# An adaptive-layernorm block with 32 experts: weights transposed on the host instead of on the chip

**Profile.** The page is one execution under the profiler, slowest core; times in us unless marked ns, Lnnn a source line. Parts: engine busy times, 40 slices in busy tenths (PEclk is TensorE's granted clock), DMA queues, the critical chain, the costliest instruction groups (busy, mean ns, idle before and its releaser), DMA issues.

```text
span 403.4 us, 8119 instructions
## 1 busy us (share of the span) xinstructions
PE 254.7 (63%) x2223; PEld 211.8 (52%) x2224; DVE 281.5 (70%) x655; ACT 186.1 (46%) x333; POOL 210.3 (52%) x253
## 2 busy tenths in 40 slices
PE   1875977878313656899999999985799930000000
PEld 0474966767212535788898888874588820000000
DVE  2797798988778875667777777754567978544444
ACT  4053666677590624556666656652356521111110
POOL 1002444555400038888888777865000777777771
PEclk9969899999756555999999999999899975555555
DMA  6936698897240003556666666689955334444442
GB/s 235 361 105 189 203 245 233 237 248 197 68 130 0 1 13 93 157 170 201 191 200 182 199 185 186 188 116 118 173 171 171 93 98 137 143 126 128 125 130 65
DMA packets 53158, 62.61 MB, mean 155 GB/s; under 512 B 5722, under 2 KB 46732, under 8 KB 53140
## 3 DMA queue, kind: packets, MB, share of 16 engines
q1 hardware_dynamic: 44976, 39.78, 32.3%
q0 software_dynamic: 7680, 20.98, 22.9%
q10 hardware_dynamic: 484, 1.63, 1.1%
HBM read 45.55 MB, written 16.82 MB: 155 GB/s over the span
## 4 chain that ended last, share of the span: by engine, by line
PE 26%; DMA 11%; POOL 11%; issue 5%; DVE 4%; ACT 1%; DVEq 0%; ACTq 0%; SPq 0%; POOLq 0%
PE bank L1316 13%; POOL wgu L535 11%; DMA expert_out_dram<-mix_room 7%; PE bank L1298 6%; PE bank L1288 5%; DMA wgu<-expert_out_dram,slot_of 3%; PE bank L1306 2%; DVE wgu L1076 2%; DMA nat<-hidden_dram,col 1%; DVE mix_room L1023 1%; ACT wgu L694 1%; DVE wgu L1079 1%; DVE mix_room L1046 0%; DVEq L1076 0%; POOL nat L520 0%
## 5 line engine op out<-in xcount | busy, mean ns | idle before, releaser
L520 POOL DMA_INDIRECT nat<-hidden_dram,col x96 | 95.0, 989 | 23.9 <-issue 22.1
L535 POOL DMA_INDIRECT wgu<-expert_out_dram,slot_of x64 | 63.8, 997 | 50.7 <-DMA expert_out_dram<-mix_room 31.5
L1316 PE MATMUL bank<-wgu,bc 128*128 x672 | 86.8, 281 | 0.0
L1316 PEld LDWEIGHTS bank<-wgu,bc 128*128 128x128 f16 x672 | 67.8, 101 | 8.8
L677 ACT ACTIVATE bc<-bank 128x1024 f16<-128x1024 f16 x56 | 57.0, 1018 | 10.7 <-PE bank L1288 10.7
L1298 PE MATMUL bank<-wdn,wmod_s 128*128 x336 | 46.9, 276 | 10.0 <-DVE wmod_s L1038 9.9
L1046 DVE TENSOR_SCALAR mix_room<-bank 128x512 f32<-128x512 f32 x56 | 38.7, 691 | 14.8 <-PE bank L1316 11.1
L683 ACT ACTIVATE mix_room<-mix_room 128x256 f32<-128x256 f32 x56 | 23.3, 417 | 54.7 <-DVE mix_room L1046 54.0
L1288 PE MATMUL bank<-ident,nat 128*128 128x128 f16 x448 | 36.0, 226 | 13.4 <-DMA nat<-hidden_dram,col 9.2
L1076 DVE SCALAR_TENSOR_TENSOR wgu<-wgu,weight 128x256 f32<-128x256 f32 x48 | 23.3, 486 | 29.3 <-ACT wgu L694 24.0
L1023 DVE COPY mix_room<-bank 128x512 f32<-128x512 f32 x48 | 32.9, 685 | 12.9 <-DMA expert_out_dram<-mix_room 11.2
(11 more groups left out here) (174 smaller groups left out, 439.5 us busy)
## 6 DMA issues: line engine op xcount, KB each, us to landing
expert_out_dram<-mix_room SPq DMA_DIRECT2D x48, 256.0 KB
nat<-in_L_ffn_gate_w_dram SPq DMA_DIRECT2D x16, 256.0 KB, 4.0
nat<-in_L_ffn_up_w_dram SPq DMA_DIRECT2D x16, 256.0 KB, 4.1
nat<-in_L_ffn_down_w_dram SPq DMA_DIRECT2D x32, 128.0 KB, 4.3
xs<-in_L_attn_x_dram SPq DMA_DIRECT2D x4, 512.0 KB, 11.2
bc<-mod_rows_dram SPq DMA_DIRECT2D x16, 128.0 KB, 4.2
bc<-mod_rows_dram SPq DMA_DIRECT2D x8, 256.0 KB, 5.4
hidden_dram<-h SPq DMA_DIRECT2D x8, 256.0 KB, 5.0
```

The source lines that it names most:

```text
L520: pool.indirect_dma_start(xg[:, place, g, :], None, hid_dram, bass.IndirectOffsetOnAxis(ap=col[:, place, g:g + 1], axis=0))\
L535: pool.indirect_dma_start(yg[:, t % CU, k, :], None, y_dram, bass.IndirectOffsetOnAxis(ap=slot_of[:, t, k:k + 1], axis=0))\
L1316: ins = pe.matmul(bank[2 + slot][:, g * 2 * I:(g + 1) * 2 * I], xT[:, slot, g, a * C + c, :], w[:, c, m, :], start=(n == 0), stop=(n == 3 ...
```

**Old kernel.**

| what | value |
|---|---|
| median of three runs | 405.58 us |
| span of the profiled execution | 403.4 us |
| TensorE matmuls, busy | 254.7 us (63%) |
| VectorE, busy | 281.5 us (70%) |
| ScalarE, busy | 186.1 us (46%) |
| GpSimd, busy | 210.3 us (52%) |
| DMA packets | 53,158, of 62.61 MB |
| of these under 2 KB | 46,732 |
| 52 to 62 us: TensorE, VectorE, GpSimd busy | 7.93, 9.46, 5.00 us |
| 52 to 62 us: granted clock, DMA share | 1.00, 0.90 |
| 102 to 122 us: TensorE busy, granted clock | 3.54 us, 0.72 then 0.50 |

**Computes.**

```python
mod = (silu(c) @ wmod).reshape(8, 6, 1, 256)      # sa, ca, ga, sb, cb, gb; |ga|, |gb| at least 0.25
h = layernorm(x) * (1 + ca) + sa
seg = h @ W_in.T
state_t = d * state_(t-1) + (1 - d) * seg_t        # d = sigmoid(decay), over the 256 tokens
x = x + ga * (state @ W_out.T + bias)
h = layernorm(x) * (1 + cb) + sb                   # then, per token
score = sqrt(softplus(h @ router_w.T))             # the four best of score + expert_bias
ffn(h, g, u, w) = (silu(clip(h @ g.T)) * clip(h @ u.T)) @ w.T
x = x + gb * (sum of p_e * ffn(h, gate_e, up_e, down_e) + ffn(h, shared))
```

**Modification.** The host lays out every weight already transposed: for each expert one row per partition that holds gate, up and down, 768 fp32 values (`WN`), in one array with the shared expert. A pair is then one transfer, its fp16 halves are made straight from `nat`, and no weight goes through TensorE or PSUM. `wgu` and `wdn` become views of one tile `wall`. The conditioning vector, the decay, the router and attention weights, and x and the output are also laid out by the host with the partition first, so the small transposes at the start fall away too. The factor 1 - d is put on W_out instead of W_in.

```diff
-        wgu = sb("wgu", [P, E + 1, C, 2, 2 * I], fp16)
-        wdn = sb("wdn", [P, E + 1, 2, D], fp16)
+        wall = sb("wall", [P, E + 1, 2, WN], fp16)
+        wgu = wall[:, :, :, 0:C * 2 * I].rearrange("p e h (c n) -> p e h c n", c=C)
+        wdn = wall[:, :, :, C * 2 * I:WN]
...
             def load_pair(pair, slot):
-                e = ds(2 * pair, 2)
-                sp.dma_start(nat[:, slot, 0, :, :], gate_w[e, :, :].rearrange("e i d -> i e d"))\
-                  .then_inc(nat_ld[slot], 16)
-                sp.dma_start(nat[:, slot, 1, :, :], up_w[e, :, :].rearrange("e i d -> i e d"))\
-                  .then_inc(nat_ld[slot], 16)
-                for j in range(2):
-                    sp.dma_start(nat[:, slot, 2, j, :].rearrange("p (r i) -> p r i", i=I),
-                                 down_w[ds(2 * pair + j, 1), :, :].rearrange("e (r p) i -> p (e r) i", p=P))\
-                      .then_inc(nat_ld[slot], 16)
+                sp.dma_start(nat[:, slot, :, :], w_all[:, ds(2 * pair, 2), :]).then_inc(nat_ld[slot], 16)
...
-                sp.wait_ge(pair_ps, UNITS * s + 3)
-                load_pair(PPB * (s + 1), 0)
+                sp.wait_ge(pair_hi, PPB * s + h + 1)
+                sp.wait_ge(pair_lo, PPB * s + h + 1)
+                load_pair(PPB * (s + 1) + h, h)
...
             def hi_half(s, u):
-                act.wait_ge(pair_ps, UNITS * s + u + 1)
-                w, j = pair_weights(s, u)
-                act.activation(w[:, :, 0, :], bank[5 + j][:, :].rearrange("p (c n) -> p c n", c=2),
-                               ACT.Copy, scale=SPLIT).then_inc(pair_hi, 1)
+                act.wait_ge(nat_ld[u], 16 * s + 16)
+                act.activation(pair_weights(s, u, 0), nat[:, u, :, :], ACT.Copy, scale=SPLIT).then_inc(pair_hi, 1)
...
             def lo_half(s, u):
-                dve.wait_ge(pair_hi, UNITS * s + u + 1)
-                w, j = pair_weights(s, u)
-                dve.scalar_tensor_tensor(w[:, :, 1, :], bank[5 + j][:, :].rearrange("p (c n) -> p c n", c=2),
-                                         SPLIT, w[:, :, 0, :], ALU.mult, ALU.subtract).then_inc(pair_lo, 1)
+                dve.wait_ge(pair_hi, PPB * s + u + 1)
+                dve.scalar_tensor_tensor(pair_weights(s, u, 1), nat[:, u, :, :], SPLIT, pair_weights(s, u, 0),
+                                         ALU.mult, ALU.subtract).then_inc(pair_lo, 1)
...
                 if batch(s):
-                    transposes(s, (0, 1))
...
-                    transposes(s, (2,))
...
-                    transposes(s, range(3, UNITS - 1))
```

More of the change, by code:

```diff
@@ L45, in at_least, with adaln_block @@
     engine.wait_ge(semaphore, value)
[L48 to L51, removed]
+def adaln_block(nc, x_t, w_attn, decay, bias, router_w, expert_bias, w_all, cond, wmod, out_t,
+                B, S, D, E, I):
     K = 4
@@ L64, in adaln_block @@
     NR = 5
+    WN = C * 2 * I + D
     PAIRS = E // 2
@@ L71, in adaln_block @@
     CU = 8
-    x_t = x.rearrange("b s d -> (b s) d").rearrange("(t p) d -> p t d", p=P)
-    out_t = out.rearrange("b s d -> (b s) d").rearrange("(t p) d -> p t d", p=P)
     mod_dram = nc.dram_tensor("mod_rows_dram", (B, NR * D), fp32, kind="Internal").ap()
@@ L113, in adaln_block @@
         wmod_s = sb("wmod_s", [P, C, NM * D], fp32)
-        c_s = sb("c_s", [B, D], fp32)
         cT = sb("cT", [P, C, B], fp32)
@@ L120, in adaln_block @@
         modT = sb("modT", [P, 2 * C, B], fp32)
-        dec = sb("dec", [C, P], fp32)
         keep = sb("keep", [P, C], fp32)
         omk = sb("omk", [P, C], fp32)
-        wa_n = sb("wa_n", [P, 2, C, D], fp32)
-        wa_k = sb("wa_k", [P, C, D], fp32)
         wa_T = sb("wa_T", [P, 2, C, D], fp32)
-        rt_n = sb("rt_n", [E, D], fp32)
+        rt_n = sb("rt_n", [P, C, E], fp32)
         rt_T = sb("rt_T", [P, C, 2, E], fp16)
-        nat = sb("nat", [P, 2, 3, 2, D], fp32)
-        nat_sh = sb("nat_sh", [P, 3, D], fp32)
+        nat = sb("nat", [P, 2, 2, WN], fp32)
+        nat_sh = sb("nat_sh", [P, WN], fp32)
         stats = sb("stats", [P, 2, 6], fp32)
@@ L181, in adaln_block @@
         tile_token = [hot_room(r.bitcast(fp16), RT)
-                      for r in (mix_room[:, 5, :], nat_sh[:, :, :].rearrange("p a d -> p (a d)"))]
+                      for r in (mix_room[:, 5, :], nat_sh[:, :])]
         col = sb("col", [P, STEPS, G], i32)
-        nat_rows = nat[:, :, :, :, :].rearrange("p a b c d -> p (a b c) d")
+        nat_rows = nat[:, :, :, :].rearrange("p a b (c d) -> p (a b c) d", d=D)
         xg = nat_rows[:, 0:U, :].rearrange("p u n -> p (u n)").bitcast(fp16)\
@@ L196, in adaln_block @@
         hid = mix_room[:, 5, :].rearrange("p (u g n) -> p u g n", u=2, g=G)
-        free = wgu[:, 0:E, :, :, :].rearrange("p e c h n -> p (e c h n)").bitcast(fp32)\
+        free = wall[:, 0:E, :, :].rearrange("p e h n -> p (e h n)").bitcast(fp32)\
             .rearrange("p (r d) -> p r d", d=D)
@@ L214, in adaln_block @@
         consts2 = sem("consts2")
-        c_act, cT_ps, cT_ok, mod_ps, rows_ok, modT_ps, modT_ok, keep_ok, rows_stored = (
-            sem(n) for n in ("c_act", "cT_ps", "cT_ok", "mod_ps", "rows_ok", "modT_ps", "modT_ok",
+        c_act, mod_ps, rows_ok, modT_ps, modT_ok, keep_ok, rows_stored = (
+            sem(n) for n in ("c_act", "mod_ps", "rows_ok", "modT_ps", "modT_ok",
                              "keep_ok", "rows_stored"))
         dve_step = sem("dve_step")
-        w_ps, wa_ok, w_hi, w_lo = (sem(n) for n in ("w_ps", "wa_ok", "w_hi", "w_lo"))
-        dec_ps, gates_step = sem("dec_ps"), sem("gates_step")
+        wa_ok, w_hi, w_lo = (sem(n) for n in ("wa_ok", "w_hi", "w_lo"))
+        gates_step = sem("gates_step")
         ln1_var, ln1_sd, ln1_stat = (sem(n) for n in ("ln1_var", "ln1_sd", "ln1_stat"))
         nat_ld = [sem(f"nat_ld{n}") for n in range(2)]
-        pair_ps, pair_hi, pair_lo = sem("pair_ps"), sem("pair_hi"), sem("pair_lo")
+        pair_hi, pair_lo = sem("pair_hi"), sem("pair_lo")
         xh_ok, xhT_ps, hT_ok, proj_ps, state_ok, attn_ps = (
@@ L289, in adaln_block, with pair_weights @@
         SCORED = (slice(0, SPLIT_AT), slice(SPLIT_AT, NT))
[L291 to L296, removed]
+        def pair_weights(s, u, half):
+            return wall[:, ds(2 * (PPB * s + u), 2), half:half + 1, :].rearrange("p e h n -> p e (h n)")
         def rows_of(b):
@@ L341, in _ @@
         def _(sp):
-            sp.dma_start(c_s[:, :], cond).then_inc(ld_cond, 16)
+            sp.dma_start(cT[:, :, :], cond).then_inc(ld_cond, 16)
             def load_x(n):
@@ L348, in _, with next_pair @@
             load_x(0)
[L349 to L350 removed]
+            sp.dma_start(wa_T[:, :, :, :], w_attn).then_inc(ld_attn, 16)
             for n in range(1, XL):
                 load_x(n)
[L353 to L356, removed]
+            sp.dma_start(nat_sh[:, :], w_all[:, E, :]).then_inc(ld_shared, 16)
             def load_pair(pair, slot):
[L359 to L367 removed]
+                sp.dma_start(nat[:, slot, :, :], w_all[:, ds(2 * pair, 2), :]).then_inc(nat_ld[slot], 16)
             for h in range(2):
                 load_pair(h, h)
[L371 to L374 removed]
+            def next_pair(s, h):
+                sp.wait_ge(pair_hi, PPB * s + h + 1)
+                sp.wait_ge(pair_lo, PPB * s + h + 1)
+                load_pair(PPB * (s + 1) + h, h)
             sp.wait_ge(rows_ok, 1)
             sp.dma_start(mod_dram, rows[:, :, :].rearrange("b r d -> b (r d)")).then_inc(rows_stored, 16)
[L379 removed]
+            next_pair(0, 0)
             sp.wait_ge(rows_stored, 16)
@@ L397, in body @@
                     if not (isinstance(s, int) and s == 0):
-                        next_first_pair(s)
+                        next_pair(s, 0)
                     sp.wait_ge(xb_ok, s + 1)
@@ L411, in body @@
                     for h in range(1, PPB):
-                        sp.wait_ge(pair_ps, UNITS * s + 3 * h + 3)
-                        load_pair(PPB * (s + 1) + h, h)
+                        next_pair(s, h)
                 if batch(s - 2):
@@ L541, in _ @@
         def _(act):
-            act.dma_start(dec[:, :], decay.rearrange("(c p) -> c p", p=P)).then_inc(ld_decay, 16)
-            act.dma_start(wmod_s[:, :, :], wmod.rearrange("(c p) n -> p c n", p=P)).then_inc(ld_wmod, 16)
+            act.dma_start(keep[:, :], decay).then_inc(ld_decay, 16)
+            act.dma_start(wmod_s[:, :, :], wmod).then_inc(ld_wmod, 16)
             act.dma_start(bias8[:, :], bias.rearrange("(a d) -> a d", a=1).to_broadcast([B, D])).then_inc(ld_small, 16)
@@ L548, in _ @@
             act.wait_ge(ld_cond, 16)
-            act.activation(c_s[:, :], c_s[:, :], ACT.Silu).then_inc(c_act, 1)
+            act.activation(cT[:, :, :], cT[:, :, :], ACT.Silu).then_inc(c_act, 1)
             act.wait_ge(ld_decay, 16)
-            act.activation(dec[:, :], dec[:, :], ACT.Sigmoid).then_inc(keep_ok, 1)
+            act.activation(keep[:, :], keep[:, :], ACT.Sigmoid).then_inc(keep_ok, 1)
```

(128 more changed lines are left out.)

17 lines of the change are left out of this document (6 added, 11 removed).

**Forecast.** VectorE was taken to set the pace while expert weights are prepared. Steady batches were to come out even and the start to gain 1.3 + 1.5 + 1.0 - 0.7 = 3.1 us, giving 402.5 us, range 396 to 409.

**Effect.** New time over old: 1.0129, so slower.

The changed kernel took 410.17 us in the median (409.01 to 411.06, four runs), beside 404.63 us for the kernel before (402.55 to 405.94): ratio 1.0129, 95% interval 1.0085 to 1.0173. It is slower by 5.5 us. Run once more beside the experiments it took 408.11 us against 400.87 us, ratio 1.0191 (1.0135 to 1.0247). The experiments are compared in that second setting; their kernels before ran at 400.8 to 400.9 us. Why both kernels ran 2 to 4 us faster there is not shown; the one profile of the kernel before is from the first setting.

The account below looks back on a forecast made before the run.

Parts of the forecast that it names:

- VectorE's busy time per batch stays even: Expert weight preparation: merged subtractions give VectorE 0.55 us a batch, and waits beside GpSimd take back 0.5 to 0.6.
- The steady batches come out even: Steady batches of the mixer: VectorE's 0.55 us gain is cancelled by the GpSimd charge, so no net change.
- The meeting with GpSimd: Both low halves now read SBUF and are disturbed by GpSimd: 0.5 to 0.6 us a batch, about one half wait.
- A gain of 3.1 us at the start: Start of the kernel: 1.3 + 1.5 + 1.0 - 0.7 us, the whole forecast gain.
- 1.3 us for the projection: Start: hT is complete at 24.5 us but the projection starts at 25.8, behind transposes; 1.3 us gained.
- 1.5 for the weights: Start: TensorE waits 4.0 us for a pair of weights; one issue instead of four lands it about 1.5 us earlier.
- 1.0 for the statistics: Start: earlier statistics and fewer small evictions may give 1 us.
- 0.7 for overlap: Start: 0.7 us taken off the summed gains for overlap with other waits.
- The strongest way to the other side: Six steady batches: both low halves wait 1.3 us each for GpSimd, about 415 us; slower by over 0.5% had chance 0.22.
- TensorE more often at the lower of its two clocks: A less busy TensorE could drop from 2.4 to 1.2 GHz and lengthen the projection chain; no size or separate chance.

**Why the prediction was wrong.**

The prediction said faster by about 3 us, 402.5 us with a range of 396 to 409. The kernel before took 404.63 us. The kernel took 410.17 us, 5.5 us slower, outside the range.

**The main cause.** Making the fp16 halves straight from SBUF put two waits into the steady loop of the mixer, and a batch went from 9.93 to 11.27 us; with what came behind the last of these batches, the mixer ended 9.0 us later. The larger: a staging slot is now free when VectorE has made its low half, no longer when TensorE has transposed it, and SyncE, which works in order, held the small loads of modulation rows (and a store) behind that. With only the order of those issues altered, the changed kernel went from 408.1 to 402.5 us; GpSimd's wait for rows fell from 18.4 to 10.3 us in 40 us (13.7 in the kernel before), and to nothing ahead of its first addition, where it had been 15.7. The smaller: the low half now reads two SBUF operands and takes turns with GpSimd's operations. With one operand taken from PSUM at the same place and waits, in a kernel that leaves out the low halves' values, the time went to 404.0 us and the low half from a mean of 1.97 us (42 to 102 us) to 1.75 us. With both alterations it took 398.5 us, below the 400.9 us of the kernel before in that setting, so these two costs, 9.6 us together, are more than the whole loss of 7.2 us there. Whether the length of the merged low half, one operation of 1,536 elements that gives its slot back only at its end, is a part of the first cost was not run.

**VectorE's busy time per batch stays even: right.** Six low halves of 0.67 us became two; the prediction gave back 0.55 us a batch for that and charged about as much for meeting GpSimd. Busy time per batch was 9.1 us before and 9.0 us after. The two low halves took 3.85 us of that (prediction: 3.5 and 0.5 to 0.6 on top). That the total comes out so even is in part luck: the residual addition, which already met GpSimd in the kernel before, fell from 1.30 to 0.97 us in the mean, and other operations grew. An undisturbed low half of 1,536 elements took 1.75 us, the figure predicted.

**"The steady batches come out even": the step that failed.** The sum put the steady batches at nothing, and they cost 1.34 us each. It passed from the busy time of VectorE to the length of the batch, as if the engine that was busiest before would stay busy. It did not: in 40 us VectorE was idle for 8.1 us, where it was 3.4. Everything was priced by the engine on which it ran, and nothing by who gives the buffer back. The diff showed that the wait ahead of the load had moved from the transposes to the low halves, and in SyncE's loop the row loads stand behind it in the same queue, as they did before; no term of the sum stood for it. In the timeline the low half ended at 70.96 us and the rows went out at 71.74, 5.1 us after the start of the gated product (VectorE's product of the W_out result and ga, whose end frees one of the rows), where the kernel before issued them 2.6 to 2.7 us after it (69.04 against 66.33, 78.86 against 76.22).

**The meeting with GpSimd was priced on one side only.** The charge was laid on VectorE; GpSimd's additions were lengthened as well, one of them from 1.27 to 2.66 us, and ScalarE's cast, the next high half and the next low half stand behind them. What it is worth was measured with the row loads in time: without the meeting a batch falls from 10.22 to 9.57 us, 0.65 us, near the 0.5 to 0.6 us charged. So the mechanism was right and the size about right. Two things about it were not. The charge was set off against 0.55 us of VectorE's time that did not shorten a batch; and the price came from 1.30 us as the length of a residual addition beside GpSimd, which is the mean of four, one undisturbed (0.67 us) and three disturbed (1.25 to 1.79).

**A gain of 3.1 us at the start: half.** It was added up from 1.3 us for the projection, 1.5 for the weights and 1.0 for the statistics, less 0.7 for overlap. The projection started 1.9 us earlier and the awaited weights were used 1.8 us earlier, but GpSimd's first and third addition moved by only 1.5 us each. So the terms overlap by more than the 0.7 us allowed; which of them hides behind which was not run.

**The strongest way to the other side** was given as both low halves waiting a whole GpSimd operation, 415 us. The side was right and the way was not: a low half was lengthened by 0.2 to 0.4 us in the mean and by 1.05 us at the most (2.80 us), not 1.3 each time, and more than half of the loss came from SyncE's order, which this way did not have.

**TensorE more often at the lower of its two clocks: seen, and no cost shown.** The prediction named this as a second way to a loss, without a price. The granted clock, the mean over its two levels of 1.2 and 2.4 GHz, fell from 1.00 to 0.79 in 52 to 92 us, as TensorE went from 32.3 to 26.6 us busy in those 40. With 24 idle transposes per batch put back it rose to 0.93 and the kernel took 408.8 us, beside 408.1 us without them. With the row loads first and one operand in PSUM the kernel was faster than the kernel before at a clock of 0.80.

**Behind the mixer.** Of the 9.0 us by which the mixer ended later, 8.7 were left when the gathers began (155.44, was 146.71) and 4.4 when the combination began (316.76, was 312.40). The expert stage between them does the same work; it took 165.7 us in the profiled kernel before and 161.3 us in the changed kernel. In the six profiles taken with the experiments it took 159.8 to 162.5 us, among them 162.1 us in the kernel before with its slot given back late, which has the same expert stage as the kernel before. So the 165.7 us stand alone, and the change is not shown to have won anything there; why that one profile is longer is not known.

**What to carry to other kernels.**

When work leaves an engine, ask who now gives back the buffer that it read, at what moment, and what stands behind that wait in the queue that refills it; put small loads that others wait for ahead of a load that waits for a slot. Taking a round trip through PSUM away may also turn a VectorE operation with one SBUF operand into one with two, which then takes turns with GpSimd. And when an engine's busy time per batch is kept, that says nothing yet on the length of the batch.

**What the runs showed of the hardware.**

The meeting of VectorE and GpSimd lies inside the instructions' own lengths, not in idle time, and on both sides: 2.38 us for a low half that takes 1.76 us undisturbed, and 2.66 us for an addition that takes 1.27, the one begun 0.85 us after the other (68.58 and 69.43 us). Busy time is then partly waiting. And 24 transposes of 128x128 per batch, of data that nobody reads, raised the granted clock from 0.79 to 0.93 in 52 to 92 us and changed the time by less than the intervals can tell.
